# A fused layer-norm, attention and FFN kernel: the first 512 tokens worked in two halves of 256, weight pieces requested one tile sooner, transposed copies ahead of statistics

## The chip, the cores and the metric

The kernel runs on the 8 cores of one Trainium2 chip. Every core runs the same program on its own 2,048 tokens (512 of each of the 4 sequences), and no core waits for another. The metric is the time in microseconds (us) of the slowest core. Each core has a matmul engine (PE), a vector engine (DVE), a scalar engine (ACT), a GpSimd engine (POOL) and a queue engine (SP) that here only requests transfers.

## The reference

```
xn = layernorm(x)                        # x: 4 x 4096 x 1024, over the last axis
q, k, v = split(xn @ Wqkv.T + bqkv)      # 3 x 1024 columns
s = softmax(mask + 64**-0.5 * q k) v     # attention along the axis of length 4, 16 heads
s = s @ Wproj.T + bproj
logits = xn @ sel_w.T + sel_b            # 1024 outputs x 8 components
mask = one_hot(argmax(logits))
ffn = sum_n mask_n * (xn @ comp_w[n].T + comp_b[n])
out = x + s * silu(ffn)
```

## The kernel before

**Tiling.** A core's 2,048 tokens are 16 tiles of 128 tokens by 1,024 channels. SP requests them in order into the 7 buffers of `xt` (L310). From the eighth on, a request waits until the tile seven earlier is normalized. For each tile t DVE takes the statistics (`statistics`, L719 to L722). ACT takes the square root (`square_root`, L567) and DVE the reciprocal and the offset (`inverse_root`, L726 and L728). ACT then writes the normalized tile in bf16 into one of the two buffers of `xnb` (`normalize`, L573). PE turns it with 8 transposes of 128 by 128 (`tile_transposes`, L356) into one of two PSUM banks, and DVE copies it into `xnT`, channels by tokens (`tile_evict`, L733). `normalize(t)` waits until the transposes of tile t-2 are done, and the transposes of tile t until the copy of tile t-2 is.

**The first stage of PE.** Four tiles make a block of 512 tokens. Weight piece i = 3c + comp holds the 128 columns c of queries (comp 0), keys (1) or values (2). A group is one piece on one block: 8 matmuls of 512 columns (`qkv_matmuls`, L368) into one PSUM bank. ACT evicts it with the bias (`qkv_evict`, L582). On block 0 PE works the groups of pieces 0, 2, 3 and 5. Keys are kept as differences to block 0, so there are no key groups on it. On blocks 1 to 3 PE works pieces 0, 2, 1, 3, 5 and 4. The key groups (1 and 4) read `xd`, the block minus block 0, which DVE writes (`block_less`, L757) once the block's four tiles are copied. Between the groups of blocks 0 to 2 the transposes of the next block's four tiles are placed by hand, one tile after a group. A block begins when the copies of all its tiles are done (`tr_out`).

**The order on ACT.** ACT first normalizes tiles 0 to 3. Then it takes the groups in PE's order, and ahead of the eviction of pieces 0, 2, 3 and 5 stands `square_root` of tile t+1 with `normalize` of tile t, t being the next one, from tile 4 on. This order is not changed.

**The order on DVE.** A loop of steps holds it. Step s has `statistics(s)`, then `inverse_root(s-1)`, then `tile_evict(s-3)`; steps 10, 14 and 18 end with `block_less` of blocks 1, 2 and 3. All engines work their instructions strictly in the order written. A wait stops everything behind it on the same engine.

**The weight pieces.** POOL requests 8 pieces for the first stage in the order 0, 2, 3, 5, 1, 4, 6, 7 (`load_weight`, L1005). A piece is 512 KB of float32 in memory and is converted to bf16 on the way. POOL waits for x tile 2 before the first of them. Further pieces wait until a buffer of the ring comes free.

**After the first stage** come the other six column blocks of queries, keys and values, with the attention scores between them (L378), then 32 rounds of component and selection matmuls (L398, L416), and last the projection (L525). They are not touched.

Of the kernel before, what the change touches and what calls it, by code (L numbers as in the profile page):

```python
# [19 lines left out]
KC = 8  # L20
# [15 lines left out]
def qkv_unit(c, comp, tb):  # L36

    if c < 2:
        return 4 + (tb - 1) * 6 + c * 3 + (0, 2, 1)[comp] if tb else c * 2 + comp // 2
    if c == 7:  # L40
        return 77 + (3 + tb, tb - 1, 7 + tb)[comp]
    return 22 + (c - 2) * 11 + (tb, 3 + tb, 7 + tb)[comp]
# [7 lines left out]
def sel_step(oc, n, h):  # L50

    return oc * 14 + (n - 1) * 2 + h + 1
# [17 lines left out]
def build_program():  # L70
# [18 lines left out]
    def sb(es, name, shape, dt):  # L89
        return es.enter_context(nc.sbuf_tensor(name, shape, dt))  # L90

    xnT = sb(es0, "xnT", [128, KC, 2048], BF16)
# [62 lines left out]
    def qkv_bank(u):  # L155
        return slot[(u % 6) // 2][:, (u % 2) * 512:(u % 2) * 512 + 512]

    def aux_bank(i):
        return aux[:, (i % 2) * 512:(i % 2) * 512 + 512]

    def sem(name):
        return es0.enter_context(nc.semaphore(name))
# [4 lines left out]
    x_in = [sem(f"x_in{i}") for i in range(NXT)]  # L167
# [7 lines left out]
    tr_out = sem("tr_out")  # L175
# [6 lines left out]
    qkv_pe = sem("qkv_pe")  # L182
# [46 lines left out]
    def home(i):  # L229


        return i % NRING if i < 24 else i % 4 if i < 92 else i - 88

    def weight(i):
        return ring[:, home(i)]

    def weight_wait(e, i):
        if i < 24:
            e.wait_ge(w_in[home(i)], 16 * (i // NRING + 1))
        elif i < 92:  # L240
            e.wait_ge(w_in[home(i)], 16 * (3 + (i - 24) // 4 + 1))
        else:
            e.wait_ge(w_in[home(i)], 16 * 4)
# [105 lines left out]
    def tensor_program(e):  # L349
        def tile_transposes(t):  # L350
            e.wait_ge(xn_ok, t + 1)
            if t >= 2:
                e.wait_ge(tr_out, t - 1)
            bank = aux_bank(t).bitcast(BF16)
            for k in range(KC):
                tr = e.transpose(bank[:, k * 128:(k + 1) * 128], xnb[:, t % 2, k * 128:(k + 1) * 128], ident[:])  # L356
            tr.then_inc(tr_pe, 1)

        def qkv_matmuls(c, comp, tb):
            u, i = qkv_unit(c, comp, tb), c * 3 + comp  # L360
            if u >= 6:
                e.wait_ge(qkv_out, u - 5)
            less = comp == 1
            if less:
                e.wait_ge(xd_ok, tb)
            for k in range(KC):
                mov = xd[:, k, tb - 1, :] if less else xnT[:, k, tb * 512:(tb + 1) * 512]
                mm = e.matmul(qkv_bank(u), weight(i)[:, k, :], mov, start=(k == 0), stop=(k == KC - 1))  # L368
            mm.then_inc(qkv_pe, 1)

        def score_matmuls(j):
            e.wait_ge(prod_ok, j + 1)
            if j == 0:
                e.wait_ge(tr_out, NT)
            i = j % 16
            pj = prod[:, j % 2, :].rearrange("p (m b) -> p m b", m=NSEQ)
            for g in range(4):
                mm = e.matmul(aux_bank(j // 16)[32 * g:32 * g + 32, :], Zr[:, 30 - 2 * i:62 - 2 * i],  # L378
                              pj[:, :, g * 128:(g + 1) * 128], start=(i == 0), stop=(i == 15))
            mm.then_inc(sc_pe, 1)  # L380
# [147 lines left out]
                    mm.then_inc(proj_pe, 1)  # L528

        e.wait_ge(const_ok, 7)  # L530
        for t in range(4):
            tile_transposes(t)
        for tb in range(4):
            e.wait_ge(tr_out, 4 * tb + 4)
            for i in ((0, 2, 3, 5) if tb == 0 else (0, 2, 1, 3, 5, 4)):
                if tb == 0 or tb == 1 and i % 3 == 1:
                    weight_wait(e, i)
                qkv_matmuls(i // 3, i % 3, tb)
                turn = (0, 2, 3, 5) if tb == 0 else (2, 1, 5, 4)
                if tb < 3 and i in turn:  # L540
                    tile_transposes(4 * tb + 4 + turn.index(i))
        for c in range(2, NC):
# [170 lines left out]
    def vector_program(e):  # L713
        def statistics(t):
            b = bn6[:, t % 2, :]
            e.wait_ge(x_in[t % NXT], 16 * (t // NXT + 1))
            if t >= 2:
                e.wait_ge(var_ok, t - 1)
            e.bn_stats(b[:, 0:6], xt[:, t % NXT, 0:512]).then_inc(stat_ok, 1)  # L719
            e.bn_stats(b[:, 6:12], xt[:, t % NXT, 512:1024]).then_inc(stat_ok, 1)  # L720
            e.wait_ge(stat_ok, 2 * t + 2)
            e.bn_aggr(mv[:, t, :], b).then_inc(var_ok, 1)  # L722

        def inverse_root(t):
            e.wait_ge(std_ok, t + 1)
            e.reciprocal(rstd[:, t:t + 1], std[:, t:t + 1]).then_inc(rsq_ok, 1)  # L726
            e.wait_ge(rsq_ok, t + 1)
            e.scalar_tensor_tensor(out=nmr[:, t:t + 1], in0=mv[:, t, 0:1], scalar=-1.0, in1=rstd[:, t:t + 1],  # L728
                                   op0=ALU.mult, op1=ALU.mult).then_inc(rs_ok, 1)

        def tile_evict(t):
            e.wait_ge(tr_pe, t + 1)
            e.tensor_copy(out=xnT[:, :, t * 128:(t + 1) * 128],  # L733
                          in_=aux_bank(t).bitcast(BF16).rearrange("p (k b) -> p k b", k=KC)).then_inc(tr_out, 1)
# [19 lines left out]
        def block_less(m):  # L754

            e.wait_ge(tr_out, 4 * m + 4)
            e.tensor_tensor(out=xd[:, :, m - 1, :], in0=xnT[:, :, m * 512:(m + 1) * 512],  # L757
                            in1=xnT[:, :, 0:512], op=ALU.subtract).then_inc(xd_ok, 1)
# [163 lines left out]
                                in1=residual(u)[:, part], op=ALU.add).then_inc(out_ok, 1)  # L922

        for step in range(NT + 3):
            if step < NT:
                statistics(step)
            if 1 <= step <= NT:
                inverse_root(step - 1)
            if step >= 3:
                tile_evict(step - 3)  # L930
            if step > 6 and step % 4 == 2:
                block_less(step // 4 - 1)
        e.wait_ge(bt_in, 16)
# [69 lines left out]
    def gpsimd_program(e):  # L1003
        def load_weight(i):
            e.dma_start(out=weight(i).rearrange("p k o -> p (k o)"),  # L1005
                        in_=w_h[i]).then_inc(w_in[home(i)], 16)

        def add_rows(d):

            e.wait_ge(cp_in[d % 2], 16 * (d // 2 + 1))  # L1010
            e.dma_start(out=stage[:, d % 2, :], in_=ws_h[(d // 7) * 8 + d % 7 + 1],  # L1011
                        accum_op=ALU.add).then_inc(st_in[d % 2], 16)

        e.memset(eps_t[:], 1e-5).then_inc(const_ok, 1)
        e.memset(ident[:], 0.0).then_inc(const_ok, 1)
        e.memset(Zr[:], 0.0).then_inc(const_ok, 1)
        e.wait_ge(const_ok, 3)
        e.affine_select(out=ident[:], in_=ident[:], compare_op=ALU.not_equal, fill=1.0, base=0,
                        pattern=[[-1, 128]], channel_multiplier=1).then_inc(const_ok, 1)
        e.memset(Zr[0:64, 30:31], 1.0).then_inc(const_ok, 1)  # L1020
        e.wait_ge(const_ok, 5)
        e.memset(Zr[64:128, 31:32], 1.0).then_inc(const_ok, 1)
        e.wait_ge(const_ok, 6)
        e.memset(zt[:], 0.0).then_inc(const_ok, 1)
        e.wait_ge(x_in[2], 16)
        for i in (0, 2, 3, 5, 1, 4) + tuple(range(6, 24)):
            if i >= NRING:
                e.wait_ge(qkv_pe, qkv_unit((i - NRING) // 3, (i - NRING) % 3, 3) + 1)
            load_weight(i)
        for i in range(24, 28):  # L1030
            e.wait_ge(qkv_pe, qkv_unit((i - NRING) // 3, (i - NRING) % 3, 3) + 1)
            load_weight(i)
        for d in range(4):
            add_rows(d)
        for r in range(NROUND):
            oc, p = r // 4, r % 4
            if p == 0:
                add_rows(oc * 7 + 4)
                add_rows(oc * 7 + 5)
            elif p == 1:  # L1040
                add_rows(oc * 7 + 6)
            elif oc + 1 < NC:
                add_rows(oc * 7 + 2 * p + 3)
                add_rows(oc * 7 + 2 * p + 4)
            e.wait_ge(p4_pe, r + 1)
            load_weight(28 + 2 * r)
            load_weight(29 + 2 * r)
        for i in range(92, 96):
            e.wait_ge(sel_pe, sel_step(7, i - 88, 1))
            load_weight(i)  # L1050

    with nc.Block() as block:
        block.sync(sync_program)
        block.tensor(tensor_program)
        block.scalar(scalar_program)
        block.vector(vector_program)
        block.gpsimd(gpsimd_program)
# [45 lines left out]
```

## Time and profile before

| | |
|---|---|
| median of 3 runs | 1041.65 us (1041.22 to 1041.73) |
| the profiled execution: its time | 1043.09 us |
| its span, slowest core (core 0) | 1041.2 us |
| spans of the 8 cores | 1036.5 to 1041.2 us |
| PE busy | 1010.3 us, 97% of the span |
| DVE busy | 763.9 us, 73% |
| ACT busy | 350.6 us, 34% |
| POOL busy | 104.0 us, 10% |
| mean memory traffic | 126 GB/s |

The times on the page are those of one core from its first to its last instruction. An engine's idle time is given with what released it. The shares are means over the whole span. The change lies in the first 65 us, so its stretch has to be read by itself.

### The profile page before, as it was taken

How to read it: one execution, taken by the hardware profiler on the slowest of the kernel's cores; microseconds unless marked ns; L12 is line 12 of the kernel's file. 1: busy time of each engine (PE TensorE's matmuls, PEld its weight loads, DVE VectorE, ACT ScalarE, POOL GpSimd, SP SyncE). 2: the span in 40 equal slices, each digit the busy share in tenths (PEclk: the TensorE clock that was granted, in tenths of full speed). 3: DMA queues.
4: the chain of work that ended last, by engine and by line, in shares of the span. 5: the costliest groups of instructions: out<-in, count | busy, mean ns of one | idle time of the engine just before them, and what ended most of it. 6: DMA issues, size and time to landing. Idle time of an engine off the chain costs nothing.

```text
span 1041.2 us, 14488 instructions; the slowest of 8 cores (1036.5 to 1041.2 us)
## 1 busy us (share of the span) xinstructions
PE 1010.3 (97%) x4800; PEld 455.4 (44%) x4800; DVE 763.9 (73%) x804; ACT 350.6 (34%) x389; POOL 104.0 (10%) x163
## 2 busy tenths in 40 slices
PE   3899999999999999999999999999999999999998
PEld 2443443344444444444444444444444444444443
DVE  5744469678787779777887888787775677577676
ACT  4643353443234323332432243234323422421200
POOL 2010001011011111011101111101111011000100
PEclk9999999999999999999999999999999999999999
DMA  9734367774557545554755475554445345542397
GB/s 245 182 41 92 41 105 154 170 174 110 119 116 155 114 102 140 123 122 102 162 122 112 105 177 122 104 130 102 102 101 112 82 117 101 121 97 61 59 287 261
DMA packets 44647, 131.30 MB, mean 126 GB/s; under 512 B 6432, under 2 KB 6560, under 8 KB 44576
## 3 DMA queue, kind: packets, MB, share of 16 engines
q0 software_dynamic: 21888, 54.54, 32.7%
q1 hardware_dynamic: 22688, 75.85, 23.3%
q8 instruction: 40, 0.66, 0.3%
q14 instruction: 31, 0.25, 0.1%
HBM read 117.52 MB, written 8.65 MB: 121 GB/s over the span
## 4 chain that ended last, share of the span: by engine, by line
PE 94%; DVE 3%; DMA 1%; issue 1%; ACT 0%; DVEq 0%; SPq 0%; ACTq 0%
PE slot L416 37%; PE slot L398 37%; PE slot L368 14%; PE slot L525 5%; PE slot L378 1%; DMA abuf<-scr 1%; DMA xt<-x 1%; DVE bn L719 1%; DVE bn L720 0%; PE slot L356 0%; DVE prod L767 0%; DVE P2q L803 0%; DVE xnT L733 0%; DVE T1q L807 0%; DVE rstd L726 0%
## 5 line engine op out<-in xcount | busy, mean ns | idle before, releaser
L398 PE MATMUL slot<-xnT,ring 128*128 128x512 bf16 x1792 | 405.1, 379 | 0.0
L398 PEld LDWEIGHTS slot<-xnT,ring 128*128 128x128 bf16 x1792 | 175.3, 98 | 211.4
L888 DVE SCALAR_TENSOR_TENSOR mask<-slot,bd,Mx 128x1024 uint16<-128x1024 f32 x96 | 123.0, 1281 | 111.2 <-PE slot L398 111.1
L416 PE MATMUL slot<-Tx,comb 128*128 128x512 bf16 x768 | 174.9, 379 | 0.0
L903 DVE COPY_PREDICATED Fg<-mask,Cb 128x1024 bf16<-128x1024 uint16 x112 | 134.0, 1222 | 4.1 <-DVE Cb L857 4.1
L368 PE MATMUL slot<-xnT,ring 128*128 128x512 bf16 x512 | 121.4, 391 | 8.3 <-DVE xnT L733 8.3
L416 PE MATMUL slot<-xnT,ring 128*128 128x512 bf16 x512 | 115.7, 379 | 0.0
L416 PEld LDWEIGHTS slot<-Tx,comb 128*128 128x128 bf16 x768 | 75.1, 98 | 90.6
L892 DVE SCALAR_TENSOR_TENSOR Mx<-slot,bd,Mx 128x1024 f32<-128x1024 f32 x80 | 102.7, 1284 | 8.4
L1005 POOL DMA_DIRECT2D ring<-w x96 | 52.3, 553 | 547.0 <-PE slot L416 386.1
L1011 POOL DMA_DIRECT2D stage<-ws x56 | 50.6, 911 | 329.9 <-DMA stage<-stage 309.7
L616 ACT COPY snap<-slot 128x1024 f32<-128x1024 f32 x32 | 32.4, 1012 | 147.2 <-PE slot L416 147.2
L368 PEld LDWEIGHTS slot<-xnT,ring 128*128 128x128 bf16 x512 | 49.4, 100 | 70.6 <-issue 19.6
L416 PEld LDWEIGHTS slot<-xnT,ring 128*128 128x128 bf16 x512 | 50.0, 98 | 60.4 <-issue 0.2
L767 DVE TENSOR_TENSOR prod<-qk 128x2048 bf16<-128x2048 bf16 x32 | 38.8, 1223 | 42.3 <-PE slot L378 34.9
L605 ACT COPY snap<-slot 128x1024 f32<-128x1024 f32 x32 | 32.4, 1014 | 109.8 <-PE slot L416 109.8
L626 ACT ACTIVATE Cb<-slot,bt 128x1024 bf16<-128x1024 f32 x32 | 35.7, 1114 | 98.9 <-PE slot L416 98.9
L599 ACT COPY snap<-slot 128x1024 f32<-128x1024 f32 x32 | 32.4, 1012 | 94.0 <-PE slot L416 94.0
L582 ACT ACTIVATE qk<-slot,bt 128x512 bf16<-128x512 f32 x56 | 38.2, 687 | 68.4 <-PE slot L368 66.9
L416 PE MATMUL slot<-xnT,comb 128*128 128x512 bf16 x256 | 60.5, 379 | 0.0
L416 PE MATMUL slot<-Tx,ring 128*128 128x512 bf16 x256 | 60.5, 379 | 0.0
L652 ACT CAST ring<-stage 128x1024 bf16<-128x1024 f32 x56 | 58.7, 1049 | 0.0
(75 smaller groups left out, 758.1 us busy)
## 6 DMA issues: line engine op xcount, KB each, us to landing
stage<-stage SPq DMA_DIRECT2D x56, 512.0 KB, 4.0
stage<-ws POOLq DMA_DIRECT2D x56, 512.0 KB, 7.0
ring<-w POOLq DMA_DIRECT2D x96, 256.0 KB, 5.1
abuf<-scr SPq DMA_DIRECT2D x64, 256.0 KB, 4.9
xt<-x SPq DMA_DIRECT2D x16, 512.0 KB, 10.3
out<-Tx SPq DMA_DIRECT2D x15, 512.0 KB, 6.6
stage<-xf SPq DMA_DIRECT2D x9, 512.0 KB, 7.2
stage<-ws SPq DMA_DIRECT2D x8, 512.0 KB, 4.6
```

The costliest lines, as they stand in the source:

```text
L368: mm = e.matmul(qkv_bank(u), weight(i)[:, k, :], mov, start=(k == 0), stop=(k == KC - 1))
L398: mm = e.matmul(ps[:, q * 512:(q + 1) * 512], difference(d)[:, k, :], xnT[:, k, tok:tok + 512], start=(k == 0), stop=(k == KC - 1))
L416: mm = e.matmul(ps[:, q * 512:(q + 1) * 512], stat[:, k, :], mov[:, k, q * 512:(q + 1) * 512], start=(first and k == 0), stop=(k == KH - 1 ...
L525: mm = e.matmul(slot[u % 4][:, q * 512:(q + 1) * 512], weight(i)[:, k, :], attnT[:, k, tok:tok + 512], start=(k == 0), stop=(k == KC - 1))
L582: e.activation(dst, qkv_bank(u), AF.Identity, bias=bt[:, c * 3 + comp:c * 3 + comp + 1]).then_inc(qkv_out, 1)
L652: e.copy(out=difference(d).rearrange("p k o -> p (k o)"), in_=stage[:, d % 2, :]).then_inc(diff_ok, 1)
L767: e.tensor_tensor(out=prod[:, j % 2, :].rearrange("p (m b) -> p m b", m=NSEQ), in0=qk[:, c % 3, 1, :].rearrange("p (m b) -> p m b", m=NSEQ ...
L888: e.scalar_tensor_tensor(out=mask[:, h, :], in0=ps[:], scalar=bd[:, col:col + 1], in1=Mx[:, h, :], op0=ALU.add, op1=ALU.is_gt).then_inc(ma ...
L892: e.scalar_tensor_tensor(out=Mx[:, h, :], in0=ps[:], scalar=bd[:, col:col + 1], in1=Mx[:, h, :], op0=ALU.add, op1=ALU.max).then_inc(max_ok, 1)
L903: e.copy_predicated(out=Fg[:, oc, h * 1024:(h + 1) * 1024], mask=mask[:, h, :], data=Cb[:, h, :]).then_inc(pick_ok, 1)
L1005: e.dma_start(out=weight(i).rearrange("p k o -> p (k o)"), in_=w_h[i]).then_inc(w_in[home(i)], 16)
L1011: e.dma_start(out=stage[:, d % 2, :], in_=ws_h[(d // 7) * 8 + d % 7 + 1], accum_op=ALU.add).then_inc(st_in[d % 2], 16)
```

## The change

1. **Two halves.** PE works the four groups of block 0 as eight half groups of 256 tokens (`half_group`). It transposes tiles 0 and 1 and waits for their copies. It then works the first half of pieces 0, 2, 3 and 5, each after a wait for its piece, with the transposes of tiles 2 and 3 behind the first and the second half group. Then it waits for the copies of tiles 2 and 3 and works the second halves, each followed by the transposes of one of tiles 4 to 7. A group is announced to ACT after its second half.
2. **Pieces one tile sooner.** POOL waits for x tile 1 instead of x tile 2 before the first weight piece.
3. **Copies ahead of statistics.** In a step of DVE, `tile_evict(s-3)` stands ahead of `statistics(s)` and `inverse_root(s-1)`.
4. **Tiles turned one group sooner.** On blocks 1 and 2 the transposes follow pieces 0, 2, 3 and 5 instead of 2, 1, 5 and 4.

```
+        def half_group(c, comp, half):
+
+            u, i = qkv_unit(c, comp, 0), c * 3 + comp
+            for k in range(KC):
+                mm = e.matmul(qkv_bank(u)[:, half * 256:half * 256 + 256], weight(i)[:, k, :],
+                              xnT[:, k, half * 256:half * 256 + 256], start=(k == 0), stop=(k == KC - 1))
+            if half:
+                mm.then_inc(qkv_pe, 1)
...
         e.wait_ge(const_ok, 7)
-        for t in range(4):
+        for t in range(2):
             tile_transposes(t)
-        for tb in range(4):
+        e.wait_ge(tr_out, 2)
+        for g, i in enumerate((0, 2, 3, 5)):
+            weight_wait(e, i)
+            half_group(i // 3, i % 3, 0)
+            if g < 2:
+                tile_transposes(g + 2)
+        e.wait_ge(tr_out, 4)
+        for g, i in enumerate((0, 2, 3, 5)):
+            half_group(i // 3, i % 3, 1)
+            tile_transposes(4 + g)
+        for tb in range(1, 4):
             e.wait_ge(tr_out, 4 * tb + 4)
-            for i in ((0, 2, 3, 5) if tb == 0 else (0, 2, 1, 3, 5, 4)):
-                if tb == 0 or tb == 1 and i % 3 == 1:
+            for i in (0, 2, 1, 3, 5, 4):
+                if tb == 1 and i % 3 == 1:
                     weight_wait(e, i)
                 qkv_matmuls(i // 3, i % 3, tb)
-                turn = (0, 2, 3, 5) if tb == 0 else (2, 1, 5, 4)
+                turn = (0, 2, 3, 5)
                 if tb < 3 and i in turn:
                     tile_transposes(4 * tb + 4 + turn.index(i))
...
         for step in range(NT + 3):
+            if step >= 3:
+                tile_evict(step - 3)
             if step < NT:
                 statistics(step)
             if 1 <= step <= NT:
                 inverse_root(step - 1)
-            if step >= 3:
-                tile_evict(step - 3)
...
-        e.wait_ge(x_in[2], 16)
+        e.wait_ge(x_in[1], 16)
         for i in (0, 2, 3, 5, 1, 4) + tuple(range(6, 24)):
```

## Rows read from the trace of the kernel before

**Rows 1.** The page's first line: the span of the slowest core and of all.

```profile
span 1041.2 us, 14488 instructions; the slowest of 8 cores (1036.5 to 1041.2 us)
```

**Rows 2.** Busy time by stretch, core 0: length, engines, granted clock, DMA share, GB/s.

```profile
64.40:207.00 142.60, 139.44 (x700) 57.47 (x701) 85.34 (x77) 58.17 (x84) 14.17 (x24) 0.99 0.56 109
207.00:1041.00 834.00, 829.30 (x3844) 375.77 (x3844) 636.45 (x629) 257.25 (x254) 83.95 (x120) 1.00 0.56 125
```

**Rows 3.** PE's waits from 64 us to the end: total, times, longest.

```profile
PE slot L378 <- DVE prod L767: 3.2, 2, 1.9
```

**Rows 4.** Timeline of PE, core 0: start, duration, work, idle before and its releaser.

```profile
21.61 3.57 PE L368 MATMUL slot<-xnT,ring 128*128 128x512 bf16 x8 [3.15 <-DVE xnT L733]
24.97 1.06 PE L356 MATMUL slot<-ident,xnb 128*128 128x128 bf16 x8
...
32.38 0.61 PE L356 MATMUL slot<-ident,xnb 128*128 128x128 bf16 x8
35.12 5.30 PE L368 MATMUL slot<-xnT,ring 128*128 128x512 bf16 x16 [2.13 <-DVE xnT L733]
...
51.05 3.61 PE L368 MATMUL slot<-xnT,ring 128*128 128x512 bf16 x16 [1.94 <-DVE xnT L733]
54.50 0.61 PE L356 MATMUL slot<-ident,xnb 128*128 128x128 bf16 x8
...
64.40 3.61 PE L368 MATMUL slot<-xnT,ring 128*128 128x512 bf16 x16 [1.05 <-DVE xnT L733]
```

**Rows 5.** Requests of x tiles 1 and 2 by SP, and their landing.

```profile
L310 SPq DMA_DIRECT2D xt<-x x2: 416/424/432, 1.5 to 2.0; - x2
...
DMA to landing us min/median/max: 5.9/6.6/7.2
```

**Rows 6.** Timeline of POOL, core 0: the requests of the first 8 weight pieces.

```profile
9.79 4.38 POOL L1005 DMA_DIRECT2D ring<-w  x8 [7.01 <-DMA xt<-x]
```

**Rows 7.** Landing of the first request, piece 0; the fourth request, piece 5, and its landing.

```profile
DMA to landing us min/median/max: 9.9/9.9/9.9
...
L1005 POOL DMA_DIRECT2D ring<-w x1: 565/565/565, 11.5 to 11.5; - x1
...
DMA to landing us min/median/max: 17.7/17.7/17.7
```

**Rows 8.** DMA queues from 14 to 15 us: packets, MB, share of 16 engines.

```profile
q0 software_dynamic: 7, 0.01, 17.5%
```

**Rows 9.** The same from 20 to 21 us.

```profile
q1 hardware_dynamic: 47, 0.19, 56.9%
q0 software_dynamic: 45, 0.08, 44.9%
```

**Rows 10.** The requests at L1005 up to 70 us: nine, the last one alone.

```profile
L1005 POOL DMA_DIRECT2D ring<-w x9: 535/572/669, 9.8 to 66.8; - x9
...
DMA to landing us min/median/max: 4.1/17.7/28.4
```

**Rows 11.** Timeline of DVE, core 0: copies of tiles 0, 1, 4 and 7.

```profile
13.28 0.69 DVE L733 COPY xnT<-slot 128x1024 bf16<-128x1024 bf16 x1
...
15.74 0.69 DVE L733 COPY xnT<-slot 128x1024 bf16<-128x1024 bf16 x1
...
26.62 0.69 DVE L733 COPY xnT<-slot 128x1024 bf16<-128x1024 bf16 x1
...
34.28 0.69 DVE L733 COPY xnT<-slot 128x1024 bf16<-128x1024 bf16 x1
```

**Rows 12.** Timeline of ACT, core 0: an eviction and the next tile normalized.

```profile
25.28 0.69 ACT L582 ACTIVATE qk<-slot,bt 128x512 bf16<-128x512 f32 x1 [5.55 <-PE slot L368]
...
26.05 1.23 ACT L573 ACTIVATE xnb<-xt,nmr,rstd 128x1024 bf16<-128x1024 f32 x1
```

**Rows 13.** Busy time from 36 to 38 us, core 0, columns as in Rows 2.

```profile
36.00:38.00 2.00, 2.00 (x7) 0.76 (x6) 2.00 (x3) 0.39 (x1) 0.00 (x0) 0.59 1.07 281
```

**Rows 14.** The same stretch of core 6.

```profile
36.00:38.00 2.00, 0.92 (x5) 0.48 (x6) 1.79 (x4) 0.90 (x1) 0.00 (x0) 1.00 1.14 258
```

## The prediction

> **What bounds the kernel now.** I read the page's span first, then the busy time by stretch, PE's waits behind the first stage, and then the timelines of PE, POOL, DVE and ACT over the first 65 us beside the landings of the transfers. The span is that of the slowest of eight like cores [rows 1]. From 64.4 us to the end PE is busy for 139.4 of 142.6 and 829.3 of 834.0 us [rows 2], and its longest sum of waits there is 3.2 us, for DVE products that themselves follow PE's groups [rows 3]. So whatever time PE starts block 3 (64.40 us now) is passed on whole to the end. The question is only by how much that start moves.
>
> Up to there PE is held by a chain. Its first group starts at 21.61, released by DVE's copy of tile 3; block 1 at 35.12, after 2.13 us of idle time; block 2 at 51.05 after 1.94; block 3 at 64.40 after 1.05 [rows 4]. Each of these waits names the last copy of the block (L733). In steady state 16 matmuls of 512 columns take 3.45 us (51.05 to 54.50), 0.216 each, so a group costs 1.73 us; a tile's transposes cost 0.45. The group at 21.61 takes 3.36 to the next start, 0.42 a matmul, which is the lower of the two levels (1.2 against 2.4 GHz). Sixteen matmuls at 35.12 take 5.30 instead of 3.61, 1.7 lost [rows 4], and there the granted clock is 0.59 on core 0 [rows 13], while core 6 keeps 1.00 [rows 14].
>
> **The weight pieces.** x tiles 1 and 2, requested at 1.5 and 2.0, land at 7.4 and 9.2 [rows 5]; POOL starts its requests at 9.79, 0.6 after the latter [rows 6]. With the change it starts at 8.0, 1.8 us sooner. The first piece lands 9.9 after its request, at 19.7; the fourth, number 5, is requested at 11.5 and lands at 29.2 [rows 7], so they come 3.2 apart. The queue of the pieces (q0) moves its first packets between 14 and 15 us [rows 8], more than 4 us after the first request, and then shares evenly with the x queue, 45 packets to 47 in a microsecond [rows 9]. Both queues have work waiting, so I keep the share and only move the pieces by 1.8 us: pieces 0, 2, 3 and 5 land at 17.9, 21.1, 24.3 and 27.4. What this takes from the x tiles is half of 1.8 us, 0.9 us of lateness for tiles 7 and on. DVE will come to tile 7 only behind the copy of tile 4, at 30.5 below. No cost.
>
> The bounds of this landing: if the first packets are held by the x tiles queued ahead of them and not by the request, nothing moves and it is 29.2. If the 4 us are only a backlog that an earlier request escapes, the nearest row is the ninth piece, requested alone at 66.8, which lands 4.1 us after its request [rows 10]; the first would land at 12.1 instead of 17.9, and piece 5 at 21.6 at the very least. I take 27.4, the value between, since the start before was long with the same x tiles ahead of it.
>
> **Two halves, block 0.** Now PE turns tile 4 behind the first group alone, at 24.97, and needs piece 5 last, 1.73 ahead of the transposes at 32.38 [rows 4]. In the new order it needs piece 5 before it turns tile 4. That is the point that decides. Copies of tiles 0 and 1 go from 13.28 and 15.74 [rows 11] to about 12.1 and 14.5 by the new order on DVE, so PE could start its half groups at 15.3, but piece 0 lands at 17.9. The first half group runs at 1.2 GHz, 8 x 0.213 = 1.7 us, with the transposes of tile 2 behind it (0.9), until 20.6. The copy of tile 2 stands at the head of DVE's step 5, so DVE, free at 16.9, waits until 20.8. Step 5 lasts to 23.3, the copy of tile 3 comes at 23.9 (piece 2 at 21.1, half group, transposes), and step 6 ends at 26.4. DVE then waits for tile 4. PE works piece 3 at 24.4 and piece 5 at 27.5. At 2.4 GHz: half group to 28.35, second half of piece 0 to 29.2, transposes of tile 4, and their copy starts at 29.9. Before it was 26.62 [rows 11]: 3.3 us later.
>
> From there DVE paces. A step takes 2.46 us (13.28 to 15.74) [rows 11], ACT's part of one (eviction 0.77, normalization 1.23) [rows 12] is 2.0, PE's 1.3. Three steps on, the copy of tile 7 starts at 29.9 + 7.4 = 37.3 against 34.28, and block 1 starts at 38.1 against 35.12: **+3.0**. ACT and PE meet every step of it by 0.1 us or more: tile 6, normalized at 32.4 to 33.7, is turned by 34.4 and copied at 34.8.
>
> The other costs of the halves are nothing by this count: columns and matmul time stay the same, the 32 added weight loads of 0.1 us lie beside matmuls of 0.108 us (256 columns at 0.216 for 512), and their cover is gone only where PE waits anyway.
>
> **Copies ahead, tiles sooner, blocks 1 and 2.** From block 1's start to block 3's there are 29.28 us now: 12 groups 20.7, 8 tiles turned 3.6, the slow stretch 1.7, idle 3.0 [rows 4], and 0.3 of small gaps. With tile 11 turned behind piece 5 and copied at the head of its step, its copy starts 0.6 us ahead of the end of the block's last group, and the idle 3.0 goes. It doesn't go free. A tile now follows the eviction ahead of its normalization by one group, which takes 1.73, while eviction and normalization take 2.1 with their latency: PE waits 0.5 for tile 10, 0.6 for tile 12 (whose normalization stands behind the eviction of the block's last group) and 0.3 for tile 14, in all 1.4. DVE needs six steps, two `block_less` of 2.3 and the last copies, 27 us from tile 7's copy to tile 15's, which PE's 28 still cover. The block difference now ends 1.5 us later behind the copy, at 4.7 us after it; the key group comes after 5.2 or more. Gain 3.0 - 1.4: **-1.6**.
>
> **The clock.** This leaves +1.4. In the new order PE is busy for 1.7 of the 3.1 us ahead of piece 5. Before, a stretch with 0.6 of transposes and 2.1 idle ahead of 35.12 [rows 4] was followed by a drop to 1.2 GHz on core 0 and not on core 6 [rows 13, 14]. If the half group of piece 5, the next one and the transposes run at 1.2 GHz, tile 4's copy is 0.86 + 0.86 + 0.43 = 2.1 us later and all behind it: +3.5. The Trainium skill, "TensorE: Matmul & The Clock Gate", section "Part 1: The HAM clock gate", says that the throttled state is the default and activity releases it, which would give the +3.5. The slow stretch of block 1 can come as now or not (-1.7). I take half of the 2.1, since both levels are seen after half-idle stretches: 1.4 + 1.05 = **+2.45 us**. Sum: 1041.65 + 2.45 = **1044.1 us**. On the profiled execution's own scale, span 1041.2 of 1043.09, which lies 1.44 above the median of the runs, it is a span near 1043.7.
>
> **The rivals.**
>
> *Pieces pace PE, my forecast, 62 in 100.* Change +0.5 to +4.0. Its own range is 1042.1 to 1045.7.
>
> *The pieces do not come sooner, 12 in 100.* The request moves and the first packets stay near 14 us. For it speaks that q0's first packets move only at 14 [rows 8], behind x tiles requested earlier; against it that from then on the two queues share evenly at once [rows 9], which is no sign of one held by the other. Everything is 1.8 later: +3.2 to +5.3, near 1045.9.
>
> *Faster: the pieces come much sooner, 14 in 100.* A request that escapes the long start moves piece 5 below 27.4. Each microsecond is one off the start of block 1, down to 21.6 where the x side takes over. With piece 5 at 23.9 the copy of tile 4 comes at 26.4 and that of tile 7 at 33.8, 0.5 sooner than now; with the 1.6 gained later that makes -2.1, which is the point from which this decides; at 23 it is 1038.6. Against it speaks that piece 0 took 9.9 us now [rows 7], with the same transfers around it. The Trainium skill, "DMA: Bandwidth & Descriptors", section "Specifications", gives about 1 us to the first byte on POOL's path; by it the first packets would move at 9.0 instead of about 12.3, piece 5 would land at 24.1, and the kernel would take an estimated 1039.8 us. This trace has over 4 us in that place [rows 6, 8].
>
> *Nothing left of it, 12 in 100.* The later blocks recover all: no slow stretch in block 1 (-1.7) and no slow half groups: -0.3, 1041.3.
>
> **How the numbers follow.** A change of 0.2%, 2.1 us, is about what a measurement of this kernel can tell from no change. Slower by more: 0.38 of the first case, 0.11 of the second, 0.49. Within: 0.24 + 0.01 + 0.04 + 0.09 = 0.38. Faster: 0.10 + 0.03 = 0.13. The range for 8 in 10 runs from a -1.9 with early pieces to the +5.0 of the second case: 1039.8 to 1046.6.
>
> **What would show it.** Right: POOL's requests at about 8.0; piece 5 landing near 27.4; PE idle ahead of the half groups of pieces 2, 3 and 5 with the transfers as releasers; DVE waiting some 4 us for the transposes of tile 2 and 3 more for those of tile 4; the copy of tile 7 near 37 to 39 instead of 34.28; block 1 from 38 to 40; no idle time of 1.9 or 1.0 us ahead of blocks 2 and 3, and short waits for ACT within them; block 3 starting near 66 to 68. Wrong: piece 5 landing before 24, tile 4 turned before 26, or PE behind 64 us no longer carrying the delay to the end.

## The result, and the profile after

The changed kernel takes **1045.38 us** (median of 6) against 1041.69 us for the kernel before, run beside it: +3.7 us. The ratio is 1.0034 with a 95% interval of 1.0022 to 1.0045, so it is slower, by a third of a per cent. The forecast was 1044.1 (+2.45), in a range of 1039.8 to 1046.6. Some executions of a kernel run in a slower state of the chip (here one, of 1077.5 us): the times are medians of all its executions, while ratios, mean spans and clocks leave those out, which moves a median by 0.4 us or less, except in e6 (1047.5 instead of 1048.91).

The page of the changed kernel begins with the spans. All eight rose, by 1.9 to 6.9 us [rows 1]:

```profile
span 1043.5 us, 14553 instructions; the slowest of 8 cores (1040.8 to 1043.5 us)
```

**PE** (timeline of the slowest core, number 7: start, duration, work, idle before and its releaser), against [rows 4]:

```profile
13.61 1.01 PE L356 MATMUL slot<-ident,xnb 128*128 128x128 bf16 x8 [0.92 <-ACT xnb L592]
19.55 1.87 PE L375 MATMUL slot<-xnT,ring 128*128 128x256 bf16 x8 [4.94 <-DMA ring<-w]
21.21 1.06 PE L356 MATMUL slot<-ident,xnb 128*128 128x128 bf16 x8
22.21 1.38 PE L375 MATMUL slot<-xnT,ring 128*128 128x256 bf16 x8
23.43 0.61 PE L356 MATMUL slot<-ident,xnb 128*128 128x128 bf16 x8
26.05 1.59 PE L375 MATMUL slot<-xnT,ring 128*128 128x256 bf16 x8 [2.01 <-DMA ring<-w]
29.55 3.57 PE L375 MATMUL slot<-xnT,ring 128*128 128x256 bf16 x16 [1.90 <-DMA ring<-w]
32.91 0.75 PE L356 MATMUL slot<-ident,xnb 128*128 128x128 bf16 x8
...
41.98 1.89 PE L368 MATMUL slot<-xnT,ring 128*128 128x512 bf16 x8 [0.98 <-DVE xnT L752]
...
50.91 0.61 PE L356 MATMUL slot<-ident,xnb 128*128 128x128 bf16 x8 [0.62 <-ACT xnb L592]
...
57.77 0.61 PE L356 MATMUL slot<-ident,xnb 128*128 128x128 bf16 x8 [0.63 <-ACT xnb L592]
...
68.98 3.40 PE L368 MATMUL slot<-xnT,ring 128*128 128x512 bf16 x15
```

Read it from the releasers. Three half groups wait for a weight piece (`DMA ring<-w`), 8.9 us in all. Before, on core 0, there was no such wait. The 16 matmuls at 29.55 are the first half of piece 5 and the second of piece 0, and only behind them, at 32.91, is tile 4 turned, which was at 24.97 before [rows 4]. Block 1 starts at 41.98 and block 3 at 68.98. The idle 1.94 and 1.05 us ahead of blocks 2 and 3 are gone, and short waits for `normalize` (ACT, L592) have come in their place.

**The first piece** is requested sooner and still takes its time: POOL's timeline, and the DMA queue q0 in the microsecond from 13 us, where its first packets move, against [rows 6, 8].

```profile
8.78 0.67 POOL L1024 DMA_DIRECT2D ring<-w  x1 [6.00 <-DMA xt<-x]
```

```profile
q1 hardware_dynamic: 66, 0.25, 77.3%
q0 software_dynamic: 6, 0.01, 11.6%
```

The landing of this piece (time from request, core 7), then the queues from 20 to 21 us, against [rows 7, 9]:

```profile
DMA to landing us min/median/max: 10.6/10.6/10.6
```

```profile
q1 hardware_dynamic: 49, 0.18, 65.9%
q0 software_dynamic: 48, 0.07, 38.4%
```

**DVE** (copies of tiles 2, 3, 4 and the statistics ahead of the last wait, core 7), against [rows 11]:

```profile
22.38 0.69 DVE L752 COPY xnT<-slot 128x1024 bf16<-128x1024 bf16 x1 [4.61 <-PE slot L356]
...
24.84 0.69 DVE L752 COPY xnT<-slot 128x1024 bf16<-128x1024 bf16 x1
25.45 0.68 DVE L738 BATCH_NORM_STATS2 bn<-xt 128x6 f32<-128x512 f32 x1
...
33.77 0.69 DVE L752 COPY xnT<-slot 128x1024 bf16<-128x1024 bf16 x1 [6.42 <-PE slot L356]
```

DVE stands 4.6 us for tile 2's transposes and 6.4 us for tile 4's, with statistics behind it that could run. **The clock** (busy time by stretch of core 7, columns as in rows 2):

```profile
28.00:30.00 2.00, 0.46 (x3) 0.36 (x4) 0.00 (x0) 0.00 (x0) 0.00 (x0) 0.50 1.04 255
30.00:32.00 2.00, 2.00 (x11) 1.40 (x10) 0.00 (x0) 0.00 (x0) 0.00 (x0) 0.50 0.98 216
32.00:34.00 2.00, 2.00 (x19) 1.63 (x17) 0.23 (x1) 0.79 (x3) 0.00 (x0) 0.70 1.08 265
```

The clock is at 0.50, 1.2 GHz, just when piece 5 is in (29.4 on this core). It is so on all eight cores: between the landing of piece 5 and the copy of tile 4 the mean granted clock is 0.50 on four of them and 0.57 to 0.71 on the others. Behind the first stage PE waits as little as before: from 64 us its longest sum of waits is 2.5 us against 3.2 [rows 3].

```profile
PE slot L387 <- DVE prod L786: 2.5, 2, 1.3
```

Some marks of the first stage, as a mean over the eight cores of the profiled execution (us from the span's start):

| | before | after | moved |
|---|---|---|---|
| piece 0 requested | 10.0 | 8.6 | -1.5 |
| piece 0 lands | 19.3 | 18.4 | -0.9 |
| piece 5 lands | 28.7 | 28.6 | -0.1 |
| tile 3 copied | 21.1 | 24.0 | +2.9 |
| tile 4 copied | 27.0 | 33.0 | +5.9 |
| tile 7 copied | 34.8 | 40.3 | +5.5 |
| block 1 starts | 35.7 | 41.2 | +5.6 |
| block 3 starts | 64.2 | 68.4 | +4.2 |

The mean span of the cores went from 1038.4 to 1042.2 us in the two profiled executions (+3.8) and from 1037.8 (the kernel before, run beside e1 to e4) to 1041.9 over the timed ones (+4.1): the start of block 3 is passed on nearly whole.

The change of the mean from block 1 to block 3, 28.5 to 27.1 us, hides two things. Before, four cores took 27.6 to 27.8 us at a granted clock of 1.00, and four, with a drop to 0.50 in block 1, took 29.3. With the change seven cores took 26.8 to 27.0 us at 1.00 and one, with such a drop, 28.6. At the same clock the stretch is some 0.8 us shorter; the rest of the 1.4 is that the drop came on one core instead of four.

### The profile page after: what moved, and what is told of

The parts are those of the page before. It is cut to its first block, busy times and chain, and to the rows that moved or that the text cites. A ratio compares the mean times of both kernels' runs of the same rounds, so it can differ in the third digit from the quotient of the medians.

```text
span 1043.5 us, 14553 instructions; the slowest of 8 cores (1040.8 to 1043.5 us)
## 1 busy us (share of the span) xinstructions
PE 1008.7 (97%) x4832; PEld 457.8 (44%) x4832; DVE 763.1 (73%) x804; ACT 351.7 (34%) x389; POOL 103.7 (10%) x163
## 4 chain that ended last, share of the span: by engine, by line
PE 91%; DMA 3%; DVE 3%; issue 1%; ACT 0%; SPq 0%; POOL 0%; DVEq 0%; ACTq 0%; POOLq 0%
PE slot L425 37%; PE slot L407 37%; PE slot L368 11%; PE slot L534 5%; DMA ring<-w 2%; PE slot L387 1%; DMA xt<-x 1%; DMA abuf<-scr 1%; DVE T1q L826 0%; DVE P2q L822 0%; PE slot L356 0%; DVE prod L786 0%; PE slot L375 0%; ACT xnb L592 0%; SPq L277 0%
## 5 line engine op out<-in xcount | busy, mean ns | idle before, releaser
L407 PE MATMUL slot<-xnT,ring 128*128 128x512 bf16 x1792 | 405.0, 379 | 0.0
L407 PEld LDWEIGHTS slot<-xnT,ring 128*128 128x128 bf16 x1792 | 175.3, 98 | 211.4
L425 PE MATMUL slot<-xnT,ring 128*128 128x512 bf16 x512 | 115.7, 379 | 0.0
L368 PE MATMUL slot<-xnT,ring 128*128 128x512 bf16 x480 | 109.3, 379 | 1.0 <-DVE xnT L752 1.0
L425 PEld LDWEIGHTS slot<-xnT,ring 128*128 128x128 bf16 x512 | 50.1, 98 | 60.4 <-issue 0.2
L368 PEld LDWEIGHTS slot<-xnT,ring 128*128 128x128 bf16 x480 | 45.2, 98 | 56.4 <-issue 5.2
L645 ACT ACTIVATE Cb<-slot,bt 128x1024 bf16<-128x1024 f32 x32 | 35.7, 1116 | 98.9 <-PE slot L425 98.9
L786 DVE TENSOR_TENSOR prod<-qk 128x2048 bf16<-128x2048 bf16 x32 | 38.6, 1223 | 38.7 <-PE slot L387 33.3
```

What stands on the lines that cost most here:

```text
L407: mm = e.matmul(ps[:, q * 512:(q + 1) * 512], difference(d)[:, k, :], xnT[:, k, tok:tok + 512], start=(k == 0), stop=(k == KC - 1))
L425: mm = e.matmul(ps[:, q * 512:(q + 1) * 512], stat[:, k, :], mov[:, k, q * 512:(q + 1) * 512], start=(first and k == 0), stop=(k == KH - 1 ...
L786: e.tensor_tensor(out=prod[:, j % 2, :].rearrange("p (m b) -> p m b", m=NSEQ), in0=qk[:, c % 3, 1, :].rearrange("p (m b) -> p m b", m=NSEQ ...
```

## The experiments

Twelve kernels, each run beside the kernel before, on three chips: e1 to e4 on one, e5 to e8 on the second, e9 to e12 on the third. The kernel before took 1041.14, 1041.43 and 1041.03 us beside them and 1041.69 beside the change, so a difference of two medians from different groups is uncertain by up to 0.7 us, and the ratios are the safer measure. The starts in the table are means over eight cores of one profiled execution, the clock is the mean over cores and executions.

| kernel | time, us | ratio to before (95%) | block 1 | block 3 | clock |
|---|---|---|---|---|---|
| before | 1041.03 to 1041.69 | | 35.66 | 64.16 | 0.9980 |
| the change | 1045.38 | 1.0034 (1.0022 to 1.0045) | 41.23 | 68.37 | 0.9972 |
| e1 whole groups, parts 2 to 4 | 1037.83 | 0.9964 (0.9951 to 0.9977) | 33.28 | 60.31 | 0.9992 |
| e2 halves alone | 1047.63 | 1.0055 (1.0042 to 1.0068) | 40.48 | 69.88 | 0.9971 |
| e3 change, tile 4 ahead of piece 5 | 1039.35 | 0.9984 (0.9975 to 0.9992) | 34.87 | 62.40 | 0.9988 |
| e4 copies first alone | 1038.27 | 0.9972 (0.9961 to 0.9982) | 33.59 | 60.85 | 0.9992 |
| e5 change, pieces behind tile 0 | 1043.84 | 1.0019 (1.0009 to 1.0028) | 37.13 | 64.22 | 0.9970 |
| e6 change, pieces behind tile 2 | 1048.91 | 1.0061 (1.0044 to 1.0078) | 40.80 | 68.13 | 0.9971 |
| e7 parts 2 and 3 alone | 1037.85 | 0.9969 (0.9959 to 0.9979) | 33.44 | 60.70 | 0.9991 |
| e8 e1, normalize sooner | 1036.08 | 0.9954 (0.9941 to 0.9966) | 33.54 | 58.71 | 0.9995 |
| e9 e1, tiles 4 to 7 held | 1045.26 | 1.0041 (1.0028 to 1.0054) | 39.27 | 67.91 | 0.9955 |
| e10 change, PE kept busy | 1043.93 | 1.0025 (1.0015 to 1.0035) | 38.80 | 66.16 | 0.9987 |
| e11 e8, tile 0's copy behind | 1035.58 | 0.9944 (0.9931 to 0.9958) | 33.29 | 58.40 | 0.9995 |
| e12 change, old order on DVE | 1050.35 | 1.0087 (1.0073 to 1.0101) | 40.53 | 72.49 | 0.9946 |

**e1: the change without the halves.**

```
-        for t in range(2):
+        for t in range(4):
             tile_transposes(t)
...
+        e.wait_ge(tr_out, 4)
+        for g, i in enumerate((0, 2, 3, 5)):
+            weight_wait(e, i)
+            qkv_matmuls(i // 3, i % 3, 0)
+            tile_transposes(4 + g)
```

> The changed kernel without its first part: block 0 in four whole groups again (tile 4 turned behind piece 0), pieces requested behind x tile 1, copies ahead of statistics, tiles turned one group sooner. Theory A (the loss is that tile 4 is turned only behind piece 5): copies run 2.46 us apart from 12.1, tile 3's at 19.5, block 0 starts near 20.4, tile 7's copy near 32.3, block 1 near 33 instead of 35.1 before and 40 to 42 with the change; block 3 near 61; 1039 us (1038 to 1040.5). Theory B (the order on DVE or the waits for ACT behind the sooner transposes cost it): it stays slower than before, 1043 to 1046 us. Theory C (the loss comes from x tiles made late by the earlier pieces): 1043 us or more, with DVE idle for x tiles.

Measured 1037.83, just below theory A's range, with block 1 at 33.3 and block 3 at 60.3, as it had them; B and C fall. DVE's copies of tiles 4 to 7 (core 2) run close to the 2.46 us of a step:

```profile
25.52 0.69 DVE L747 COPY xnT<-slot 128x1024 bf16<-128x1024 bf16 x1 [2.96 <-PE slot L356]
28.13 0.69 DVE L747 COPY xnT<-slot 128x1024 bf16<-128x1024 bf16 x1
30.64 0.69 DVE L747 COPY xnT<-slot 128x1024 bf16<-128x1024 bf16 x1
33.09 0.69 DVE L747 COPY xnT<-slot 128x1024 bf16<-128x1024 bf16 x1
```

So parts 2 to 4 are worth -3.3 us, and the halves on top of them cost about 7.5.

**e2: the halves alone**, with the request, DVE's order and the turns of before.

> The kernel before with the two halves of block 0 alone; request, order on DVE and turns as before. Theory A: piece 5 lands at 29 to 30, tile 4 is copied near 33, and behind it each copy stands after statistics and an inverse root that waits for ACT: block 1 near 41, block 3 near 69 to 70, 1047 us (1045 to 1049), that is slower than the whole change. Theory B (the order on DVE costs): 1042 to 1044 us, faster than the whole change.

Measured 1047.63: theory A again, with its 1047. Tile 4's copy came at 32.2, 0.8 sooner than in the whole change; between piece 5 and that copy the granted clock was 1.00 on all eight cores.

**e3: the same half groups in another order.**

```
+        for g, i in enumerate((0, 2)):
             weight_wait(e, i)
             half_group(i // 3, i % 3, 0)
+            tile_transposes(g + 2)
+        e.wait_ge(tr_out, 4)
+        half_group(0, 0, 1)
+        tile_transposes(4)
+        for i, j, t in ((3, 2, 5), (5, 3, 6)):
+            weight_wait(e, i)
+            half_group(i // 3, i % 3, 0)
+            half_group(j // 3, j % 3, 1)
+            tile_transposes(t)
+        half_group(1, 2, 1)
+        tile_transposes(7)
```

> The changed kernel with one thing moved: the second half of piece 0 and tile 4's transposes stand ahead of the first half groups of pieces 3 and 5, and the others follow in the same way; the same 8 half groups. Theory A: tile 4 is turned near 26 instead of 31 to 33, its copy near 26.5, tile 7's near 34, block 1 near 34.7, block 3 near 62: 1039 to 1040 us. Rival (half groups themselves cost, by their weight loads or by the clock between them): still above 1042 us, with block 1 above 37.

Measured 1039.35; tile 4 is copied at 26.5 instead of 33.0. Moving one half group and one tile's transposes ahead of the waits for pieces 3 and 5, with the others following in the same way, gives back 6 us. In PE's timeline (core 3) tile 4's transposes stand at 26.72, and the halves of piece 5 are in the 16 matmuls at 30.89 without a wait ahead of them:

```profile
25.06 1.86 PE L375 MATMUL slot<-xnT,ring 128*128 128x256 bf16 x8 [0.94 <-DVE xnT L757]
26.72 1.06 PE L356 MATMUL slot<-ident,xnb 128*128 128x128 bf16 x8
27.57 3.04 PE L375 MATMUL slot<-xnT,ring 128*128 128x256 bf16 x16
30.45 0.61 PE L356 MATMUL slot<-ident,xnb 128*128 128x128 bf16 x8
30.89 1.91 PE L375 MATMUL slot<-xnT,ring 128*128 128x256 bf16 x16
```

It stays 1.5 us above e1. Block 1 starts 1.6 us later there. The halves still let DVE wait for piece 0 ahead of tile 2's copy (tile 3 copied at 23.8 against 19.7); that this makes the 1.5 us was not tested by itself.

**e4: copies first alone.** The third part on the kernel before, -2.9 us.

> The kernel before with copies ahead of statistics on DVE alone. By the DVE schedule of theory A block 0 starts near 20.4 instead of 21.6, tile 4's copy no longer waits for the inverse root that waits for ACT, tile 7's copy comes near 32.3 instead of 34.3; the waits ahead of blocks 2 and 3 shrink from 1.9 and 1.0 to about 1.3 and 1.0: 1039.3 us (1038.5 to 1040.5). Theory B (this order costs by late inverse roots): 1042 us or more.

Measured 1038.27, a little below the expected range, with block 1 at 33.6, block 3 at 60.9. Before, the inverse root that waits for ACT stood ahead of tile 4's copy, as DVE's timeline on core 0 shows:

```profile
26.25 0.16 DVE L726 RECIPROCAL rstd<-std 128x1 f32<-128x1 f32 x1 [3.15 <-ACT std L567]
26.52 0.16 DVE L728 SCALAR_TENSOR_TENSOR nmr<-mv,rstd 128x1 f32<-128x1 f32 x1
26.62 0.69 DVE L733 COPY xnT<-slot 128x1024 bf16<-128x1024 bf16 x1
```

Now the copies stand first. Tile 3 is copied 1.2 us sooner, tile 4 1.8, and block 1 starts 2.1 sooner. From block 1 to block 3 there are 27.3 us instead of 28.5, and no core has the drop of the clock that four had before.

**e5 and e6: the request moved both ways**, `x_in[1]` to `x_in[0]` and to `x_in[2]` in the change.

> The changed kernel with the pieces requested behind x tile 0 instead of tile 1, some 2.5 us sooner still. Theory A (piece 5's landing sets tile 4's transposes and so block 1's start, one for one): piece 5 lands 1 to 2.5 us sooner than the 28.6 it had (mean of the cores), block 1 starts as much sooner than 41.2, 1043 to 1044.5 us, still above the kernel before. Rival (what sets it is PE's own half groups or DVE): block 1 stays at 41 and the time at 1045.4 whatever the piece does.

> The changed kernel with its second part undone: pieces requested behind x tile 2, as before the change. If the request one tile sooner is worth its 1.5 us: 1046.5 to 1047 us, block 1 near 42.5. If little of it reaches piece 5, as the landings suggest (28.7 before the change, 28.6 with it, against 19.3 and 18.4 for piece 0): 1045.4 to 1046 us.

e5: piece 5 lands at 25.4 instead of 28.6, more than the 1 to 2.5 us sooner that I expected, and block 1 starts 4.1 us sooner, at 37.1. The landing is passed on whole (3.3 us), and 0.9 more: on three cores the clock stayed at 1.00 behind piece 5, so that the copy of tile 4 came 3.5 us after it instead of 4.3. But of the 4.1 only 1.5 us reached the time (1043.84, within theory A's range). In the profiled execution block 3 starts at 64.2 as before the change, and its cores average 1038.5 us as before. There the slowest core, 0, starts block 3 at 64.39 like the others, but takes 977.5 us from there where the others take 973.2 to 974.7; its clock drops once more behind the first stage (windows of core 0):

```profile
166.00:170.00 4.00, 3.78 (x14) 1.50 (x12) 3.72 (x5) 0.46 (x1) 0.00 (x0) 0.57 0.14 38
```

So the time, which is that of the slowest core, holds a part that the start of block 3 does not set. Core 0 of the kernel before has the same drop in its profiled execution. Over all executions the cores of e5 average 1039.5 against 1037.9. No stage times stand for those, so where the rest went stays open. e6: piece 5 lands at 28.7, 0.1 us later than in the change's profiled execution, and block 1 hardly moves (40.8 against 41.2). But that execution of the change was a late one, with the first request at 8.6. The eight other kernels that request behind x tile 1 did so at 8.0 to 8.2 and landed piece 5 at 27.3 to 28.0, 27.7 in the mean; the four behind x tile 2 (requests at 9.7 to 10.0) landed it at 28.3 to 28.7, 28.5 in the mean. So 1.7 us of earlier request are worth some 0.8 us at the piece that counts (0.7 with the change counted in). The time, 1047.5 from four executions between 1045.3 and 1049.4, is neither of the two expected. The ratio of 1.0061 (1.0044 to 1.0078) hardly overlaps the change's, while the mean span of the cores is 1042.3 against 1041.9: what its cores differ in is how often the clock falls (cores 1 and 3, at a mean clock of 0.994, start block 3 at 70.4 and 70.5, the others from 66.2 to 68.6).

**e7: parts 2 and 3 alone.**

> The kernel before with the second and the third part alone: copies ahead of statistics and the request behind x tile 1, with whole groups and the old turns. The only difference to the copies alone (1038.27 us) is the request. Theory A: block 0 waits for the copy of tile 3, not for piece 0, and no group waits for its piece, so nothing: 1038.0 to 1038.5, block 1 near 33.5. Rival (early pieces help or hurt through the x tiles): off by 1 us or more. Against the run with whole groups, which has the sooner turns as well (1037.83), it shows what the turns are worth: 0.2 to 0.7 us.

Measured 1037.85, with blocks 1 and 3 within 0.2 us of e4's. The two medians, on different chips, differ by 0.4, and the intervals of the ratios overlap: with whole groups the request is worth nothing that these runs can tell. Against e1 the sooner turns give nothing in time (1037.83) and 0.2 us between blocks 1 and 3.

**e8: normalizations one eviction sooner, on e1.** On blocks 1 and 2:

```
-                turn = (0, 2, 3, 5)
+                turn = (0, 2, 3, 5) if tb == 0 else (2, 1, 3, 4)
...
-                    t = 4 * tb + 4 + turn.index(i)
+                    t = 4 * tb + 4 + turn.index(i) + (tb > 0)
...
```

> The kernel with whole groups and parts 2 to 4 (1037.83 us), with ACT's normalizations of tiles 10, 11 and 12 and of 14 and 15 one eviction sooner, so that they stand ahead of the evictions of pieces 1, 3 and 4. If the remaining waits of PE in blocks 1 and 2 (0.2 and three of 0.6 to 0.8 us) come from that order on ACT: block 1 unchanged at 33.3, block 3 near 58.5 instead of 60.3, 1036.0 us. Rival (DVE with its steps of 2.46 us and two block differences is the bound there already): 1037.3 or more, with the releasers of PE's waits still normalizations, now held by late inverse roots.

Measured 1036.08, block 3 at 58.7. The waits for `normalize` inside the blocks are gone from PE's timeline (core 7), and from block 1's start to block 3's there are 25.1 us instead of 27.0:

```profile
38.52 1.89 PE L368 MATMUL slot<-xd,ring 128*128 128x512 bf16 x8
40.24 1.89 PE L368 MATMUL slot<-xnT,ring 128*128 128x512 bf16 x8
41.97 0.61 PE L356 MATMUL slot<-ident,xnb 128*128 128x128 bf16 x8
42.42 1.89 PE L368 MATMUL slot<-xnT,ring 128*128 128x512 bf16 x8
```

**e9: the transposes of tiles 4 to 7 held in e1**, until behind the group of piece 5.

```
             qkv_matmuls(i // 3, i % 3, 0)
-            tile_transposes(4 + g)
+        for t in range(4, 8):
+            tile_transposes(t)
```

> The kernel with whole groups and parts 2 to 4 (1037.83 us), with the transposes of tiles 4 to 7 all behind the group of piece 5 instead of one behind each group. No half groups, one position changed. Theory A: the position of tile 4 behind piece 5 is enough by itself. Piece 5 lands near 27.4, tile 4 is copied near 30, DVE paces by 2.46, tile 7's copy near 37.4, block 1 near 38.3, block 3 near 65.4: 1042 to 1043 us. Rival (the half groups and what they do to PE's clock cost it, the position little): 1039 or less.

Measured 1045.26, 7.4 us above e1, without a half group; the rival falls. It is level with the whole change, but not made up alike. The position moves block 1 by 6.0 us against e1, of the 7.9 that the change moves it; the other 2 us of the change are a later landing of piece 5 (0.9) and the low clock behind it (1.4), less 0.4 in DVE's pace. I had expected 1042 to 1043. Tile 4's copy at 30.7 and block 1 at 39.3 are within 1 us of the sum, but from there to block 3 it took 28.6 instead of 27.0, with a mean granted clock of 0.90 to 0.95 on every core. PE's timeline (core 0) shows what is left to PE between the turns, and the first matmuls of block 1 at 0.43 each:

```profile
29.82 1.06 PE L356 MATMUL slot<-ident,xnb 128*128 128x128 bf16 x16
34.72 0.61 PE L356 MATMUL slot<-ident,xnb 128*128 128x128 bf16 x8 [3.85 <-ACT xnb L588]
37.15 1.01 PE L356 MATMUL slot<-ident,xnb 128*128 128x128 bf16 x8 [1.82 <-ACT xnb L588]
39.10 1.44 PE L368 MATMUL slot<-xnT,ring 128*128 128x512 bf16 x3 [0.94 <-DVE xnT L748]
40.76 1.73 PE L368 MATMUL slot<-xnT,ring 128*128 128x512 bf16 x4 [0.22 <-issue]
```

**e10: PE kept busy in its waits.** Added work, whose results nothing reads:

```
         for g, i in enumerate((0, 2, 3, 5)):
+            for k in range((8, 0, 4, 12)[g]):
+                e.matmul(slot[2][:, 0:256], ident[:], xnT[:, k % 8, 0:256], start=True, stop=True)
             weight_wait(e, i)
```

> The changed kernel with 24 added matmuls of 256 columns that nothing reads, into an unused PSUM bank, in PE's waits for the pieces: 8 ahead of piece 0, 4 ahead of piece 3, 12 ahead of piece 5. They do nothing but keep PE busy; each lot fits the wait it stands in if PE runs at 2.4 GHz. If PE's clock is part of the loss: the half groups behind piece 5 run at 2.4 GHz, tile 4's copy comes 2.4 us behind the landing of piece 5 instead of 4.4, block 1 near 39.3 instead of 41.2, 1043 to 1043.8 us. If the clock has no part in it: 1045.4, or more where the added matmuls run into the landing.

Measured 1043.93, block 1 at 38.8, 2.4 us sooner than in the change. From the landing of piece 5 to the copy of tile 4 there are 2.6 us instead of 4.3 (means of eight cores); that is the clock. The other 0.8 us at block 1 is an earlier landing of piece 5 (27.8), which the added matmuls do not explain. The median is 1.4 us below the change's. By the ratios it is 0.9 us, and the two intervals overlap, so the gain in time is likely rather than shown; the gain behind piece 5 is the same on seven cores (2.6 us) and shown. In the windows of core 2 the clock is 1.00 where it was 0.50:

```profile
26.00:28.00 2.00, 0.44 (x5) 0.18 (x3) 0.00 (x0) 0.00 (x0) 0.00 (x0) 1.00 1.05 224
28.00:30.00 2.00, 2.00 (x23) 1.83 (x22) 0.00 (x0) 0.10 (x1) 0.00 (x0) 1.00 1.10 265
```

**e11: the best of them.** e8 with the copy of tile 0 behind the statistics and inverse root of its step.

> The fastest so far (whole groups, parts 2 to 4, normalizations one eviction sooner; 1036.08 us) with the copy of tile 0 behind the statistics and the inverse root of its step, as before; all other copies ahead. DVE waited 0.7 us for tile 0's transposes ahead of statistics that were ready. By the schedule all copies up to tile 7's come 0.6 us sooner, block 0 at 20.1 instead of 20.8, block 3 near 58.1: 1035.5 us. Rival (tile 1's or 2's transposes then hold DVE instead): the same 1036.1.

Measured **1035.58 us**, ratio 0.9944: 5.5 us below the kernel before, run beside it, and 9.8 below the change. The 0.5 us against e8 are within the intervals of the two ratios.

**e12: the change with the old order on DVE.**

> The changed kernel with its third part undone: statistics and inverse root ahead of the copy in each step. Theory A: tile 4's copy is set by piece 5 all the same, and may even come a little sooner as with the halves alone (32.2 against 33.0), for DVE has taken the next statistics ahead of it; the cost shows behind it, in idle time of 1.3 to 1.9 us ahead of blocks 2 and 3: block 3 near 69.3, 1046.5 us. Rival (the order on DVE is worth nothing once pieces pace): 1045.4.

Measured 1050.35. Tile 4's copy at 32.2 is as theory A said, though not for its reason: piece 5 landed at 27.6, 1.0 sooner than in the change, and the copy came 4.7 us behind it instead of 4.3. Blocks 1 and 2 took 32.0 us against 27.1. With copies behind, the inverse root that waits for ACT holds the copy that PE needs, and behind PE's waits the clock is low in both blocks (DVE and PE, core 3; the first group of each block takes 3.2 and 3.3 us to the next start instead of 1.73):

```profile
57.15 0.16 DVE L745 RECIPROCAL rstd<-std 128x1 f32<-128x1 f32 x1 [1.83 <-ACT std L586]
...
57.52 0.69 DVE L752 COPY xnT<-slot 128x1024 bf16<-128x1024 bf16 x1
```

```profile
41.11 3.42 PE L368 MATMUL slot<-xnT,ring 128*128 128x512 bf16 x8 [2.86 <-DVE xnT L752]
...
58.46 3.51 PE L368 MATMUL slot<-xnT,ring 128*128 128x512 bf16 x8 [2.38 <-DVE xnT L752]
61.80 0.61 PE L356 MATMUL slot<-ident,xnb 128*128 128x128 bf16 x8
```

Neither expectation held, in size. With whole groups the sooner turns are neutral (e7 and e1); with the old order on DVE and the halves they go with a loss (e2 at 1047.63 against e12 at 1050.35, which also has the earlier request).

## Why the prediction was right, and where it missed

- **The mechanism held.** Tile 4 behind piece 5 was named as the point that decides, and e3 (moved back, -6.0 us) and e9 (tiles 4 to 7 moved there without halves, +7.4, of which 6.0 at block 1) show it.
- **The landing of piece 5 was mis-sized**: taken as 27.4, bounds 21.6 and 29.2, measured 28.6. I passed the 1.8 us of the earlier request on whole. The request moved by 1.5, the first piece by 0.9, the fourth by 0.1: the pieces came 3.4 us apart instead of 3.1 (mean of the cores). In this execution the 12-in-100 rival "the pieces do not come sooner" was nearly true for piece 5. Over all kernels of the table about half of the shift arrives (27.7 against 28.5 us, see e6), and a request sooner still moves it to 25.4 (e5): the shift is neither one for one nor nothing.
- **From piece 5 to the copy of tile 4**: 2.4 at the high clock and 4.6 at the low, taken half way, 3.5; measured 4.3, with the clock low on every core, and 2.6 with PE kept busy (e10). The Trainium skill, "TensorE: Matmul & The Clock Gate", section "Part 1: The HAM clock gate", has the throttled state as the default that activity releases; the trace agrees as far as 0.50 is granted behind the wait, and 1.00 in e10, where PE was busy in it. By that rule alone I would have said +3.5.
- **DVE's pace**: 7.4 us from tile 4 to tile 7, measured 7.38.
- **Blocks 1 and 2**: -1.6, measured -1.4 (28.5 to 27.1), but the agreement is luck in part. The sum was made with the slow stretch of block 1 on both sides, and at the same clock the gain is some 0.8 us; the rest is that this stretch came on one core instead of four. The waits for ACT were 0.62 us three times (core 0), 1.9 in all, and 0.18 us more without a releaser, where I had 1.4. Nor do the sooner turns bring the gain: copies first alone makes it 27.3 (e4), and the turns take 0.2 more (e1 against e7).
- **DVE's wait for tile 4**, foreseen as 3 us more, was 6.4 us on core 7, where that copy came at 33.77 and not near 31.
- **The first byte.** More than 4 us pass between the first request (8.78) and the first packets (after 13), as before the change. The "about 1 us" of "DMA: Bandwidth & Descriptors", section "Specifications", in the Trainium skill is not met here, and the faster rival built on a short start did not come.
- **Passed on to the end**: +4.2 at block 3, +3.8 to +4.1 in the mean span, +3.7 in the time. The slowest core can lose more behind block 3, as core 0 does in e5; the sum had no such term.

Together in means: tile 4's copy came at 33.0, where the sum with half of the clock's 2.1 had 30.95. The landing makes 1.2 us of the difference and the clock 0.8, both to the slow side. Counted as a move it is 5.9 (from the mean, 27.04) where the sum had 4.35 (from core 0's 26.62), and this makes most of the difference between +2.45 and the +4.2 at block 3. What the sum left unseen is that copies first alone is worth -2.9 us (e4). Those were in the change too, and the halves took them away.

## What to carry to other kernels

A group cut in halves starts sooner only if what follows in the engine's order does not wait for more. Splitting the first group here made a whole block's next transposes wait for the last of four weight pieces. Before a wait is moved ahead of work, list what stands behind it on that engine, and put the work that feeds other engines ahead of the wait. An order on DVE that takes the result another engine waits for ahead of the next tile's statistics was worth 2.9 us here (e4), more than the earlier request and the sooner turns together.

## What the runs showed of the hardware

- With twenty-four matmuls that nothing reads placed in PE's waits (e10), the work behind the wait ran at a granted clock of 1.00 instead of 0.50 (2.4 and 1.2 GHz), and took 2.6 us to tile 4's copy instead of 4.3.
- The transfers of eight pieces requested in a row started more than 4 us after the first request, in both kernels, with x tiles queued ahead of them.
- The mean granted clock over cores and executions goes with PE's waits around the starts of blocks 1 and 2: 0.9946 in e12 and 0.9955 in e9 (single waits of 2.4 to 3.9 us in the rows above), 0.998 before (2.13 and 1.94 us), and 0.9995 in e8 and e11, where no core has a drop in these blocks.
- The same kernel meets both levels on different cores of one execution: before the change, four cores had a drop to 0.50 in block 1 and four kept 1.00; the drop cost 1.5 to 1.7 us.
- A weight piece requested 1.7 us sooner, fourth in a row and with x tiles queued ahead, landed some 0.8 us sooner (means of eight and four kernels).
